# Attention with centred values, a first normalization in setup, and a rearranged prologue

### What is the reference?

```python
mod = (_silu(L0_c) @ L0_wmod).reshape(8, 6, 1, -1)          # sa, ca, ga, sb, cb, gb
ga = (2 * (ga >= 0) - 1) * jnp.maximum(jnp.abs(ga), 0.25)   # the gates; gb alike
h = _layernorm(x) * (1 + ca) + sa
...
q1, q2, k1, k2 = (heads(h @ W, 16, 8) for W in (Wq1, Wq2, Wk1, Wk2))
v = heads(h @ Wv, 16, 16)
a1 = softmax(where(causal, q1 @ k1.T * scale, -inf)); a2 = the same of q2, k2
out = (a1 - lam * a2) @ v                      # lam: one value per head
mu = mean(out, -1); var = mean(square(out - mu), -1)      # over the 16 values of a head
merged = (out - mu) * rsqrt(var + eps) * (1 - LAM_INIT)
x = x + ga * (merged @ Wo)
h = _layernorm(x) * (1 + cb) + sb
hidden = h @ W1 + b1; q = hidden + quantum_phase(theta) * w_imag * sin(theta + 0.1 * hidden) * 0.1
x = x + gb * (relu(q) @ W2 + b2)
```

### Which lines change?

- The value weights are centred in setup: from each head's 16 columns their mean is taken away, so that `out` has no mean over a head and the norm needs neither the sum `msum` nor the subtraction `oc`. The factor -lam of the second map is multiplied in while ACT copies the product out of PSUM (`scale=factor`), not into `rc` on DVE.
- The tiles of attention are made ahead of setup. Setup now also normalizes, turns and modulates batch 0, regroups the weights, and fills the masks and ones of attention on POOL.
- In round -1 the four projections go to three banks of the second scores, not to `auxb`; the gates are clamped in slots 0 to 3 and the statistics of batches 1 to 7 are taken in slot 5 (they were in 2 and 7). The stores of the three bf16 parts are issued part by part.
- All side work of PE follows one table (`AUX`). The value product stands in t = 4 of slots 3 to 6 (it was behind the slot, 2 to 5), the projection ahead of the value products of g-3, the residue `res` behind unit 6 of DVE (it was 8), and the norm's steps on DVE stand at other units.
- Round 8 also takes the statistics of batches 0 to 6 and the coefficients of the feed-forward part, which that block did itself, and it then takes only those of batch 7.

```diff
-        setup(nc, d, keep)
-        attention(nc, d, keep)
+        with ExitStack() as early:
+            tiles = AttentionTiles(nc, early)
+            setup(nc, d, keep, tiles)
+            attention(nc, d, keep, tiles)
@@ setup @@
+        psum_x = ctx.enter_context(nc.psum_tensor("psum_x", [P, 512], F32))
...
+            pool.memset(t.causal[:, :, :], 0.0).then_inc(t.slots_set, 1)
+            pool.memset(t.ks[:, :, :, :], 1.0).then_inc(t.slots_set, 1)
+            pool.wait_ge(t.slots_set, 3)
+            pool.affine_select(out=t.causal[:, :, :], in_=t.causal[:, :, :], compare_op=ALU.is_ge, fill=NEG, base=0,
+                               pattern=[[0, TILES], [-1, P]], channel_multiplier=1).then_inc(t.slots_set, 1)
+            pool.memset(t.bmax[:, :, :, :], NEG).then_inc(t.slots_set, 1)
+            pool.memset(t.vst[:, :, :, :, :], 1.0).then_inc(t.slots_set, 1)
...
+            act.wait_ge(t.aux_done, 1)
+            act.wait_ge(t.mod_ready, 1)
+            act.activation(t.hT[:, :], psum_x[:, :], ACT.Identity, scale=k.mod[:, 0, 1, 0:1], bias=k.mod[:, 0, 0, 0:1]).then_inc(t.aux_read, 1)
...
+            pe.wait_ge(t.xn_ready, 1)
+            for c in range(TILES):
+                mm = pe.transpose(psum_x[:, c * P:(c + 1) * P], t.xn[:, c, :], k.ident[:, :])
+            mm.then_inc(t.aux_done, 1)
...
+            for c in range(TILES):
+                ins = normalize(dve, k, t.xn[:, c, :], c)
+            ins.then_inc(t.xn_ready, 1)
...
+            dve.wait_ge(k.attn_loaded, 6 * 16)
+            for j in range(4):
+                ins = dve.tensor_copy(t.wqk[:, j, :].rearrange("p (g e h) -> p g e h", e=HD, h=2),
+                                      k.wraw[:, j, :].rearrange("p (g h e) -> p g e h", h=2, e=HD))
+            ins.then_inc(t.w_ready, 1)
+            heads = k.wv[:, :].rearrange("p (h e) -> p h e", e=VD)
+            dve.tensor_reduce(t.msum[:, 0:H], heads, AX, ALU.add).then_inc(t.w_ready, 1)
+            dve.wait_ge(t.w_ready, 2)
+            dve.scalar_tensor_tensor(heads, t.msum[:, 0:H].unsqueeze(2).broadcast_to([P, H, VD]), -1.0 / VD, heads, ALU.mult, ALU.add).then_inc(t.w_ready, 1)
+            dve.wait_ge(t.mod_ready, 1)
...
+            for head in range(2):
+                rows = slice(32 * (2 * head + 1), 32 * (2 * head + 1) + VD)
+                ins = dve.tensor_copy(t.factor[rows, :], k.neg_lam[rows, head::2])
+            ins.then_inc(t.factor_ready, 1)
@@ attention @@
-GATES_AT, STATS_AT = 2, 7
...
+STATS_AT = 5
...
-Q_ORDER, K_ORDER = (0, 0, 0, 1, 1, 2), (0, 1, 2, 0, 1, 0)
+Q_ORDER, K_ORDER = (0, 0, 0, 1, 2, 1), (2, 1, 0, 0, 0, 1)
...
+AUX = {"turn_o": 1, "turn_neg": 2, "project": 3, "value": 4, "turn_x": 4, "turn_m0": 3, "turn_m1": 4, "wo": 5}
+CHUNKS = ((0, 0, S), (1, P, S), (2, 2 * P, S), (3, 3 * P, S))
+AV_AT = (2, 3, 4, 4)
+O_COPY_AT, OT_AT, NEG_COPY_AT, HIGH_AT, MID_AT, HT_AT, V_COPY_AT, MT_AT = 0, 1, 2, 3, 1, 4, 4, (3, 4)
+RES_AT = 6
+POST_AT = ((4, 0), (5, 6), (5, 8), (6, 0), (6, 2), (6, 4), (6, 6), (6, 8))
...
+        def projection(r, g):
+
+            return p2b[(g - 1) % BANKS] if isinstance(r, int) and r < 0 else auxb
...
-            pool.memset(vst[:, :, :, :, :], 1.0).then_inc(slots_set, 1)
-            pool.memset(causal[:, :, :], 0.0).then_inc(slots_set, 1)
-            pool.wait_ge(slots_set, 2)
-            pool.affine_select(out=causal[:, :, :], in_=causal[:, :, :], compare_op=ALU.is_ge, fill=NEG, base=0,
-                               pattern=[[0, TILES], [-1, P]], channel_multiplier=1).then_inc(slots_set, 1)
-            pool.memset(bmax[:, :, :, :], NEG).then_inc(slots_set, 1)
-            pool.memset(ks[:, :, :, :], 1.0).then_inc(slots_set, 1)
...
-                        act.activation(o_sb[:, g4 % 2, :], ob[:, :], ACT.Copy).then_inc(o_read, 1)
-                    if t == 0 and prep and 2 <= g < 6:
-                        j, J = g - 2, b * 4 + g - 2
-                        act.wait_ge(res_ready, J + 2)
+                        act.wait_ge(aux_done, aux_use(*lagged(r, g, 2), "turn_o") + 1)
+                        act.activation(o_sb[:, g4 % 2, :], ob[:, :], ACT.Copy, scale=factor[:, g4:g4 + 1]).then_inc(o_read, 1)
...
+                    if kind == "project":
+                        if not prep:
+                            return skip(kind)
+                        if late:
+                            aux_free(kind)
+                        elif g > BANKS:
+                            pe.wait_ge(aux_read, aux_use(r, g - BANKS, "project") + 1)
+                        mm = pe.matmul(projection(r, g)[:, :], wqk[:, g - 1, :], hT[:, :], start=True, stop=True)
+                    if kind == "value":
+                        if not prep:
+                            return skip(kind)
+                        c = g - 3
+                        aux_free(kind)
+                        mm = pe.matmul(auxb[:, 0:H * VD], hT[:, c * P:(c + 1) * P], k.wv[:, :], start=True, stop=True)
...
+                for t in range(PAIRS + 1):
+                    if t == PAIRS:
+                        if g + 1 < GROUPS and on(0) or g + 1 == GROUPS and prep:
+                            rl, gl = (r, g + 1) if g + 1 < GROUPS else (r + 1, 0)
+                            if isinstance(r, int) and r < 0:
+                                pe.wait_ge(slots_set, SET)
+                            pe.wait_ge(stack_loaded[gl % RING], (use(rl, gl) + 1) * LOADS)
+                            first_mask(rl, gl, 0)
+                            first_pair(rl, gl, 0)
+                    else:
+                        if on(0) and t:
+                            first_mask(r, g, t)
+                        if on(2):
+                            r2, g2 = lagged(r, g, 2)
+                            if t == 0:
+                                pe.wait_ge(neg_loaded[g2 % RING], (use(r2, g2) + 1) * NEG_LOADS)
+                            second_pair(r2, g2, t)
+                        if on(0) and t:
+                            first_pair(r, g, t)
+                    for kind in aux_of(g):
+                        if AUX[kind] == t:
+                            side(kind)
+                    if on(3):
+                        r3, g3 = lagged(r, g, 3)
+                        for n in range(len(CHUNKS)):
+                            if AV_AT[n] == t:
+                                product(r3 * GROUPS + g3, g3 % 2, n)
...
-            dve.wait_ge(slots_set, SET)
...
+                    if g < 4:
+
+                        gate = (k.gate_a0, k.gate_b0)[g // 2]
+                        v, size, sign = (t.rearrange("p b d -> p (b d)") for t in (gate[:, :, :], og[:, :, :], o2[:, :, :]))
+                        if g % 2 == 0:
                             fill(dve.scalar_tensor_tensor(size, v, -1.0, v, ALU.mult, ALU.max))
                             fill(dve.tensor_scalar(size, size, 0.25, None, ALU.max))
+                        else:
                             fill(dve.tensor_scalar(sign, v, 0.0, 2.0, ALU.is_ge, ALU.mult))
                             fill(dve.scalar_tensor_tensor(v, sign, -1.0, size, ALU.add, ALU.mult))
...
+                if isinstance(r, int) and r == B:
+                    if g == 0:
+                        dve.wait_ge(post_done, B - 1)
+                        for n in range(B - 1):
+                            last = collect(dve, k, n)
+                        fill(last)
+                    if g == 1:
+                        finish_stats(dve, fill, k, range(B - 1))
+                    if g == 2:
+                        dve.wait_ge(k.ffn_loaded, FFN_LOADS)
+                        phases(dve, fill, k)
+                    if g == 3:
+                        dve.wait_ge(k.th_sin, 1)
+                        coefficients(dve, fill, k)
...
-                        link(dve.reciprocal(rc[:, :, :, :].rearrange("p c h j -> p c (h j)"), oT[:, (r + 1) % 2, :, :, VD]))
-                        dve.tensor_tensor(rc[:, :, :, 1], rc[:, :, :, 1], k.neg_lam[:, :].unsqueeze(1).broadcast_to([P, TILES, H]),
-                                          ALU.mult).then_inc(rc_ready, 1)
-                    if post and (g, u) == (5, 5):
+                        dve.reciprocal(rc[:, :, :, :].rearrange("p c h j -> p c (h j)"), oT[:, (r + 1) % 2, :, :, VD]).then_inc(rc_ready, 1)
+                    if post and (g, u) == POST_AT[1]:
                         dve.wait_ge(og_ready, pb + 3)
-                        link(dve.tensor_reduce(msum[:, :], og[:, :, :], AX, ALU.add))
-                    if post and (g, u) == (5, 7):
-                        link(dve.scalar_tensor_tensor(oc[:, :, :], wide(msum), -1.0 / VD, og[:, :, :], ALU.mult, ALU.add))
-                    if post and (g, u) == (5, 9):
-                        link(dve.tensor_tensor(sq[:, :, :], oc[:, :, :], oc[:, :, :], ALU.mult))
-                    if post and (g, u) == (6, 0):
+                        link(dve.tensor_tensor(sq[:, :, :], og[:, :, :], og[:, :, :], ALU.mult))
+                    if post and (g, u) == POST_AT[2]:
```

(97 more changed lines are left out.)

297 lines of the change are left out of this document (116 added, 181 removed).

### What did one profiled run look like?

The page is one execution under the profiler, slowest core; times in us unless marked ns, Lnnn a source line. Parts: engine busy times, 40 slices in busy tenths (PEclk is TensorE's granted clock), DMA queues, the critical chain, the costliest instruction groups (busy, mean ns, idle before and its releaser), DMA issues. The chain is left out here.

```text
span 1841.3 us, 29473 instructions
## 1 busy us (share of the span) xinstructions
PE 1365.8 (74%) x8589; PEld 591.7 (32%) x8589; DVE 1323.8 (72%) x2116; ACT 1058.4 (57%) x1633; POOL 972.1 (53%) x848
## 2 busy tenths in 40 slices
PE   3488888888888878854665456566555798889898
PEld 2133333333333333322343222222122344444343
DVE  3677767677767777826787799999996656666664
ACT  1176666666656676642664445455442677777676
POOL 2032424242415252332886378888861576667677
PEclk7589999899989899885787787877776999999999
DMA  3231313131313131100000466665451866667675
GB/s 94 90 103 47 105 37 104 35 103 35 103 30 107 34 107 37 36 2 0 1 0 2 143 200 207 207 199 183 159 208 60 186 176 169 163 168 179 167 185 134
DMA packets 123663, 198.29 MB, mean 108 GB/s; under 512 B 24604, under 2 KB 60088, under 8 KB 123576
## 3 DMA queue, kind: packets, MB, share of 16 engines
q1 hardware_dynamic: 122136, 195.08, 36.5%
q10 hardware_dynamic: 1440, 2.10, 0.4%
HBM read 167.76 MB, written 28.84 MB: 107 GB/s over the span
## 5 line engine op out<-in xcount | busy, mean ns | idle before, releaser
L860 DVE TENSOR_REDUCE bmax<-p1b 128x4 f32<-128x512 f32 x640 | 413.7, 686 | 166.1 <-PE p1b L623 159.9
L565 ACT ACTIVATE pT<-p2b 128x512 f32<-128x512 f32 x640 | 349.7, 606 | 121.2 <-PE p2b L675 119.8
L1821 POOL TENSOR_TENSOR hid_l<-e_hid,hid_h 128x1024 f16<-128x1024 f32 (+1 forms) x136 | 281.2, 2075 | 129.8 <-ACT hid_h L1963 129.3
L2079 DVE TENSOR_TENSOR e_hid<-ub,share 128x1024 f32<-128x1024 f32 x128 | 156.1, 1223 | 148.2 <-ACT ub L1976 128.5
L517 POOL CAST nsp<-qneg 128x16 bf16<-128x16 f32 x64 | 12.6, 196 | 465.3 <-DVE qneg L871 465.3
L1531 PE MATMUL yb<-ch,ident 128*128 128x512 f32 x256 | 174.5, 822 | 95.4 <-POOL ch L1493 78.8
L689 PE MATMUL ob<-pT,vs 128*32 128x512 f32 (+3 forms) x2048 | 194.9, 469 | 1.4 <-POOL pT L526 1.3
L675 PE MATMUL p2b<-qs,ks 50*128 50x512 bf16 (+3 forms) x1024 | 133.2, 319 | 59.1 <-ACT pT L565 50.5
L1976 ACT ACTIVATE ub<-ub 128x1024 f32<-128x1024 f32 x128 | 129.2, 1009 | 81.5 <-PE ub L1877 79.7
L623 PE MATMUL p1b<-ks,qs 48*128 48x128 bf16 (+2 forms) x1792 | 135.4, 257 | 38.1 <-DVE bmax L860 38.1
L1963 ACT ACTIVATE hid_h<-e_hid 128x1024 f16<-128x1024 f32 (+1 forms) x136 | 139.2, 1024 | 24.2 <-DVE e_hid L2079 24.1
(11 more groups left out here) (255 smaller groups left out, 2673.4 us busy)
## 6 DMA issues: line engine op xcount, KB each, us to landing
share<-shares SPq DMA_DIRECT2D x256, 256.0 KB, 4.2
brow<-bc_rows SPq DMA_DIRECT2D x64, 512.0 KB, 4.9
crow<-bc_rows SPq DMA_DIRECT2D x64, 512.0 KB, 5.5
q_stacks<-parts SPq DMA_DIRECT2D x96, 128.0 KB
k_stacks<-parts SPq DMA_DIRECT2D x96, 128.0 KB
qs<-q_stacks SPq DMA_DIRECT2D x128, 96.0 KB, 2.2
ks<-k_stacks SPq DMA_DIRECT2D x128, 96.0 KB, 2.3
qs<-nparts SPq DMA_DIRECT2D x128, 4.0 KB
```

The lines of the kernel that those rows point to most:

```text
L565: act.activation(pT[:, g2 % 2, stored(w), :], p2b[bank_of(g2, w)][:, :], ACT.Exp, scale=SCALE).then_inc(exp_done, 1)
L860: dve.tensor_reduce(to, bank, AX, ALU.max).then_inc(first_read, 1)
L1821: pool.tensor_tensor(flat(hid_l[:, place(p), 0:n, :]), flat(hid[:, place(p), 0:n, :]), flat(hid_h[:, place(p), 0:n, :]), ALU.subtract).the ...
L2079: dve.tensor_tensor(h, u, flat(share[:, p % SHARES, :, :]), ALU.mult).then_inc(hid_ready, 1)
```

### What were the times without the change?

| | |
|---|---|
| median of 3 runs | 1857.53 us (1853.09 to 1858.41) |
| the profiled execution, time / span | 1843.09 / 1841.3 us |
| granted clock of TensorE, mean | 0.853 |
| PE / DVE / ACT / POOL busy, whole span | 74% / 72% / 57% / 53% |
| the same, 320 to 420 us (attention) | 85.35 / 73.25 / 63.39 / 34.60 us of 100 |
| last instruction of setup (ACT, gate_b) starts | 21.41 us, lasts 1.02 us |
| DVE's qneg, which ends a slot's reductions, starts (slots g = 4, 5, 6, 7 of one round, 0 of the next) | 303.11, 315.79, 329.33, 337.61, 352.11 us |
| residual of a batch (L878) starts, three rounds running | 246.77, 341.39, 434.65 us |
| feed-forward block: first instruction of DVE starts | 845.15 us |

### Faster or slower?

Run time went down by 2.9%.

| | before | after |
|---|---|---|
| median time | 1856.14 us, 4 runs (1853.09 to 1858.41) | 1804.62 us, 4 runs (1801.71 to 1811.8) |
| ratio after / before | | 0.9711, 95% interval 0.9685 to 0.9737 |
| the profiled execution, time / span | 1843.09 / 1841.3 us | 1804.78 / 1803.0 us |
| granted clock, mean | 0.853 | 0.860 |
| DVE busy in the span | 1323.8 us | 1300.4 us |

The kernel is 51.5 us faster by the medians, but the two traces differ by only 38.3 us. With it the gain can be laid out stage by stage. The borders are read off the timelines: DVE's first reduction of scores, the first, seventh and eighth residual of attention, the first `f_xn`, the first `dBx` of the scan and the end.

What follows compares the result with a forecast made beforehand. It took the start, seven attention rounds and the feed-forward entry as latency chains and summed the savings: 18 + 14 + 3 (drain) + 7 = 42 us, giving 1816 us, range 1798 to 1838 us.

Steps and rivals of the forecast that it cites:

- The rounds, put at 14 us: Seven rounds of attention: work removed from DVE saves 2 us per round, 7 x 2 = 14 us.
- the 2 us: Attention's rounds: of 3.5 us taken off DVE per round, 2 count as real, since PE's and ACT's share stays.
- the slots 4 to 6: Attention's rounds: DVE's removed work falls here, in slots lasting up to 13.5 us where others last 10 to 11.
- The start, put at 18 us: Start of attention: projections start near 26 us, first scores come near 57 us, 18 us saved.
- The drain, put at 3 us: End of attention: the drained last batch saves the same sum, subtraction and multiplication, 3 us.
- The feed-forward entry, put at 7 us: Entry into the feed-forward block: statistics and coefficients move into DVE's idle time in round 8, 7 us saved.
- the nothing that was forecast: Feed-forward block: the shorter second statistics are hidden by GpSimd's chain and count for nothing.
- The way to the other side: Attention, behind unit 6: DVE's 1.9 us wait stretches four slots of seven rounds, 53 us lost, 1869 us; slower: 0.06.

Runs made afterwards that it cites:

- run 13: Not a run number: the words are "a run 13 us below the median", the first profiled run of the unchanged kernel before, 1843.09 us against the median of 1856.14 us.

### Why was the prediction right, and which of its terms were off?

The prediction was 42 us of gain, 1816 us; measured were 1804.62 us against 1856.14 us, 51.5 us of gain, inside its range of 1798 to 1838 us. The main cause is that three chains became shorter. Against a second trace of the kernel before, of a run near the median, the six distances from the first to the seventh residual of attention lost 24.2 us (558.80 to 534.56 us), the start 17.5 us (first reduction of scores at 60.81 us and not at 78.32 us), and the entry into the feed-forward block 7.2 us (8.33 to 1.17 us). The largest part of the rounds' gain hangs on the norm's work on DVE: with that work put back alone the changed kernel took 1828.88 us, 24 us more. Each term of the sum named a chain that did become shorter, but the near fit of the total hides that the rounds were put too low, and that the clock, the fills beside DVE's work and a loss in the experts' stage had no term.

- **The rounds, put at 14 us: the mis-sized term.** The prediction took DVE's 3.5 us of removed work per round and counted 2 us as real. What the work is worth depends on what stands beside it. Put back alone into the changed kernel, it made the rounds 2.8 us longer each (551.12 against 534.56 us for six). Taken out alone from the kernel before, it made them 1.6 us shorter each (549.39 against 558.80 us), and the time 16.1 us. So the norm alone earned what the term had put down, and the rest of the 4.0 us per round came only with the rest of the change. The new places of the side work were given nothing; with the value product, the residue and its bf16 copy put back alone the rounds rose by 0.9 us each (539.70 us). No run takes out the other places.
- **The clock, which had no term.** The prediction rested on one trace of before, of a run 13 us below the median: its six rounds took 551.10 us at a granted clock of 0.92, those of the second trace, with the same DVE and ACT work, 558.80 us at 0.88, those of the changed kernel 534.56 us at 0.94. An estimate from these: 0.04 of clock went with 7.7 us in the kernel before, so 0.02 may be worth 3.9 us, and at a like clock some 12.6 us of the 16.5 us against the first trace are left, 2.1 us per round. By that estimate the 2 us were near what the shorter work gives at a like clock, and nearly half of the 24.2 us is clock. It was not luck of one run: all four runs of the changed kernel had a mean clock of 0.860 to 0.864 over the whole kernel, and fourteen runs of the kernel before, made beside the experiments, 0.833 to 0.848. Which part of the change raises it was not isolated; with the norm put back the rounds ran at 0.91, with the three side places put back at 0.91 too.
- **Slots 5 and 6 (eighths of a round) as the place of the gain: right.** They fell from 12.7 and 13.3 us to 10.9 and 11.4 to 12.5 us; slot 5 fell by 1.7 us at a clock of 1.00 in both kernels. But the prediction read the slots 4 to 6 as the long ones and the others as 10 to 11 us, and this is off: in the trace that it was made from slot 0 of that round took 14.5 us and slot 1 of the next 12.9 us. Slot 4, which lost the multiplication by -lam, gained nothing: at a clock of 1.00 it took 11.2 us before, after, and with the norm put back. With the norm alone in the kernel before it took 10.6 us, and in the changed kernel with the three side places put back 10.7 us, so the multiplication was worth 0.6 us, and the new side places took back 0.5 us.
- **The start, put at 18 us: right in size.** It gave 17.5 us against the second trace, 16.3 us against the first. Most of it is the earlier first projection, at 24.95 us and not at 37.47 us: batch 0 is normalized inside setup, and no longer idles 10.75 us behind the fills. This is read from the traces; no run puts that normalization back alone. The barrier behind setup came only about 1 us later (its last instruction at 22.43 us, before at 21.41 us) where 3 us were expected. That the gates would no longer hold up the second projection was right: its residue came at 31.83 us and not at 49.57 us. That three banks let the projections follow one another was worth next to nothing: with one bank alone put back the first score product came 0.25 us later. The fills cost in one more way that had no term. With them moved back to the start of attention, where the first normalization does not wait for them, DVE's first reduction of scores still came 6.4 us later, at 67.20 us (1810.63 us, an interval that overlaps that of the change): beside a fill of 3.51 us a step of DVE took 4.49 us and not 0.69 us.
- **The drain, put at 3 us: 1.5 to 3.1 us, by the clock.** It fell from 46.22 to 44.68 us. But the same code took 43.14 us in the trace with the fills moved back, at a granted clock of 0.76 in the drain and not 0.73. With the norm put back it took 47.19 us at 0.71.
- **The feed-forward entry, put at 7 us: right.** 7.2 us, and the rest of that stage, with the shorter second statistics in it, became 0.4 to 0.8 us shorter, close to the nothing that was forecast.
- **The way to the other side, 53 us by a wait of DVE for the projection's copy: the wait came, the loss did not.** DVE idles 29.2 us in front of 24 residues, 1.2 us each and not 1.9. But its idle time in front of the score reductions fell from 139.3 to 111.3 us over the same length of time, and putting the residue and two other pieces of side work back made the rounds slower, not faster. That the wait only took the place of another one in the same slot is the likely reading; it was not isolated.
- **Not forecast: 4 us lost in code that the change does not touch.** Scan and experts took 812.46 us in the trace of after and 808.42 and 808.23 us in those of before. From the scan's first `dBx` to the end of the last scan all three take 360 to 361 us, so the loss lies behind them, in the experts' stage. It goes with the clock there: 0.934 after, 0.942 in both traces of before. In the other traces of changed kernels the two stages took 811.6 us (one bank), 811.7 us (fills moved back) and 813.4 us (side places back), but 808.1 us with the norm put back. What sets it stays open.

### What carries over to other kernels?

Work on an engine that is busy for 73% of a stage can still be worth four fifths of its length, if it stands in a slot whose chain runs through that engine: look at the length of each slot, not at the share of the stage (here 2.8 of 3.5 us per round when the work was put back, and 1.6 us when it was taken out of the kernel before, so try it from both sides). Before a difference between two slots is explained, hold their granted clocks side by side. Ahead of a first DMA round trip, the place of long fills and of the steps of another batch on a shared engine counts, and more buffers did not help here, where a store's landing paced the chain (0.25 us). Take two traces of the kernel before ahead of a forecast of a few per cent: here they differed by 12 us, 10.6 us of it in the very stage that the change was made for.

### What did the runs show of the hardware?

The clock of TensorE made a stage of fixed instructions longer or shorter, from run to run and slot to slot. Two slots of the same kind in the kernel before, in the second and in the first trace:

```profile
449.90:462.70 12.80, 10.88 (x103) 4.50 (x100) 7.24 (x12) 7.97 (x16) 2.99 (x6) 0.87 0.14 40
```

```profile
445.30:456.70 11.40, 9.62 (x104) 4.05 (x102) 7.29 (x12) 7.80 (x16) 2.98 (x6) 1.00 0.15 45
```

DVE and ACT do the same work; with a mean granted clock of 0.87 (part of the slot at 1.2 GHz) the slot took 1.4 us longer than at 1.00 (all of it at 2.4 GHz). A low clock comes back at the same places of a round. Slot 0, where PE idles 2.4 us behind the output product while DVE makes the residual and the next normalization, has 0.79 or 0.89 in the full rounds of the changed kernel, and slot 6 has 0.73 in every other one (0.69 in the second trace of before). Two slots 0 of the changed kernel:

```profile
317.30:333.60 16.30, 12.95 (x109) 6.31 (x110) 9.11 (x17) 7.31 (x14) 3.00 (x6) 0.79 0.10 27
408.30:423.20 14.90, 11.73 (x112) 5.72 (x110) 9.04 (x17) 7.33 (x15) 3.00 (x6) 0.89 0.11 30
```

They are 1.4 us apart at 0.79 and 0.89. The Trainium skill, "TensorE: Matmul & The Clock Gate", section "What's actually happening", says that the number of matmuls that run at the low clock, and their duration, differ between runs of one kernel: "it's run-variable". The two traces of before (0.88 and 0.92 in the same stretch) agree with it.

A fill on POOL stretched a step on DVE: `TENSOR_SCALAR` of 128x1024 f32 took 4.49 us beside a fill of 3.51 us and 0.69 us without it. It did not stretch every step: a `SCALAR_TENSOR_TENSOR` of the same size took 1.54 us and not 1.23 us beside POOL's select, a short fill and the start of the second long fill, and another, wholly beside that second long fill of 3.51 us (30.93 to 34.44 us), took its usual 1.22 us. The next `TENSOR_SCALAR` was stretched again, to 1.25 us. The Trainium skill, "SBUF — State Buffer", section "SBUF: two separate sides", describes the port pair that DVE and GpSimd share as a lock: of two instructions that need it, the one that starts first holds it for its whole length, and the other fully blocks. The stretched step agrees with that: it started at 25.77 us, 0.03 us behind the first of POOL's two fills, and ended at 30.26 us, 0.55 us behind the end of the long one; the next one started at 33.73 us, inside the second long fill, and ended 0.54 us behind its end.
